# Down weights of sorted expert tiles read at register addresses by TensorE instead of from a copy

**Profiler page.** One profiled execution on the slowest core, in us unless ns is written; L12 is line 12 of the kernel. 1 busy time (PEld: TensorE's weight loads), 2 busy tenths in 40 slices (PEclk: granted clock), 3 DMA queues, 4 the chain that ended last, 5 costly groups with the idle time before them and its releaser, 6 DMA issues.

```text
span 177.6 us, 2649 instructions
## 1 busy us (share of the span) xinstructions
PE 146.2 (82%) x854; PEld 104.6 (59%) x854; DVE 93.1 (52%) x310; ACT 81.9 (46%) x149; POOL 77.2 (43%) x104
## 2 busy tenths in 40 slices
PE   0779996857999642599898899989939999999991
PEld 0525452535548422254698888946839897747771
DVE  0873799874599964038978026143305342222923
ACT  3336578676466741520777934634124161343230
POOL 1676989245006778720771000337777000673000
PEclk9999999998799998555999999999987999999999
DMA  5999920000000159719219835034999352411101
GB/s 159 254 355 347 344 78 2 4 2 0 0 0 30 50 207 358 279 46 279 90 44 333 288 136 162 4 103 125 316 366 334 135 191 83 172 46 44 59 0 59
DMA packets 26701, 26.12 MB, mean 147 GB/s; under 512 B 1984, under 2 KB 20032, under 8 KB 26688
## 3 DMA queue, kind: packets, MB, share of 16 engines
q1 hardware_dynamic: 24720, 22.42, 38.1%
q0 software_dynamic: 1536, 3.15, 5.3%
q10 hardware_dynamic: 432, 0.40, 1.5%
HBM read 8.40 MB, written 7.60 MB: 90 GB/s over the span
## 4 chain that ended last, share of the span: by engine, by line
PE 55%; issue 12%; DVE 11%; POOL 10%; ACT 7%; DMA 2%; DVEq 0%; ACTq 0%; POOLq 0%
PE y L812 10%; PE hid L787 10%; PE hid L799 9%; PE y L822 8%; POOL xs L416 6%; DVE rowsum L618 3%; PE turn_b L858 2%; PE sc_a L871 2%; PE sc_b L871 2%; DMA xin<-in_x 2%; PE y L769 2%; POOL rstd L378 2%; DVE stats L556 1%; PE sc_a L907 1%; PE turn_a L871 1%
## 5 line engine op out<-in xcount | busy, mean ns | idle before, releaser
L477 ACT ACTIVATE silu<-hid 128x512 f32<-128x512 f32 (+1 forms) x44 | 25.2, 587 | 33.0 <-PE hid L787 19.7
L416 POOL DMA_INDIRECT xs<-xn,row_of x24 | 23.7, 987 | 25.1 <-DVE row_of L692 18.2
L426 POOL DMA_INDIRECT yg<-ys,row_of x24 | 22.8, 950 | 26.1 <-DMA ys<-xg 19.4
L812 PEld LDWEIGHTS y<-wall,silu 128*128 128x128 f32 x192 | 22.4, 192 | 2.9 <-issue 2.9
L799 PE MATMUL hid<-xgt,wt 128*128 128x128 f32 x152 | 20.3, 291 | 3.9 <-issue 2.7
L812 PE MATMUL y<-wall,silu 128*128 128x128 f32 x192 | 22.4, 275 | 0.0
L787 PE MATMUL hid<-x2c,wall 128*128 128x512 f32 x48 | 22.4, 606 | 0.0
L799 PEld LDWEIGHTS hid<-xgt,wt 128*128 128x128 f32 x152 | 19.1, 204 | 5.0 <-issue 4.4
L706 DVE COPY xg<-y 128x512 f32<-128x512 f32 (+1 forms) x10 | 6.6, 664 | 22.7 <-PE y L822 22.7
L732 DVE SCALAR_TENSOR_TENSOR x<-y,comb,x 128x128 f32<-128x128 f32 x32 | 9.0, 345 | 18.2 <-PE y L812 18.1
L822 PE MATMUL y<-wt,silu 128*128 128x128 f32 x152 | 18.0, 275 | 0.0
(11 more groups left out here) (140 smaller groups left out, 218.7 us busy)
## 6 DMA issues: line engine op xcount, KB each, us to landing
wt<-wall SPq DMA_DIRECT2D x38, 256.0 KB, 3.3
xg<-xs SPq DMA_DIRECT2D x8, 256.0 KB, 4.2
ys<-xg SPq DMA_DIRECT2D x8, 256.0 KB, 2.9
xs<-blank SPq DMA_DIRECT2D x1, 1472.0 KB, 10.6
wall<-in_w_up_t SPq DMA_DIRECT2D x1, 1152.0 KB, 10.5
wall<-in_w_down_t SPq DMA_DIRECT2D x1, 1152.0 KB, 13.1
xin<-in_x SPq DMA_DIRECT2D x4, 256.0 KB, 6.5
out<-x SPq DMA_DIRECT2D x4, 256.0 KB, 2.2
```

Of the source, the lines that this page charges most:

```text
L416: nc.gpsimd.indirect_dma_start(xs[g], bass.IndirectOffsetOnAxis(ap=row_of[g][:, n:n + 1], axis=0), xn2[:, b, j], None).then_inc(rows_sent[ ...
L426: nc.gpsimd.indirect_dma_start(yg[:, SORTED.index(b), c, j], None, ys[g], bass.IndirectOffsetOnAxis(ap=row_of[g][:, n:n + 1], axis=0)).the ...
L477: nc.scalar.activation(silu[:, n % 2, half, 0:w], hid[half][:, 0:w], ACT.Silu).then_inc(silu_ready, 1)
L812: last = nc.tensor.matmul(y[k % 2][:, j * D:(j + 1) * D], silu[:, n % 2, c, j * P:(j + 1) * P], wall[:, e, F + c * P:F + (c + 1) * P], sta ...
```

**Timings so far.**

- Time, median of 3: 180.06 us (178.65 to 181.55)
- Profiled execution, own time / span of its profile: 179.44 / 177.6 us
- TensorE matmul busy: 146.2 us, 82%
- Mean granted clock of TensorE: 0.942

**Computes.**

```python
h = jnp.einsum('td,efd->tef', xt, w_up)            # F = 256
y = jnp.einsum('tef,edf->ted', jax.nn.silu(h), w_down)
out = jnp.einsum('ted,te->td', y, combine)         # combine: weights of the two best experts, else 0
hs = jnp.einsum('td,sfd->tsf', xt, shared_w_up)
out = out + jnp.einsum('tsf,sdf->td', jax.nn.silu(hs), shared_w_down)
```

**Change tried.**

`wt` and its transfers hold the up weights alone. TensorE reads the values of `tile_w` into its own registers, in front of the first up half of each group, and the down products read `wall` at the address in the register plus a constant.

```diff
-        wt = sb("wt", [P, WRING, QUAD, 2 * F])
+        wt = sb("wt", [P, WRING, QUAD, F])
...
-                    sp.dma_start(wt[:, n % WRING, i], experts[:, bass.ds(starts[t], 2 * F)]).then_inc(in_wt[n], 16)
+                    sp.dma_start(wt[:, n % WRING, i], experts[:, bass.ds(starts[t], F)]).then_inc(in_wt[n], 16)
...
         @block.tensor
         def _(pe):
+            experts = wall[:, 1:NE].rearrange("p e f -> p (e f)")
...
+            starts = {}
+
+            def load_starts(g):
+                pe.wait_ge(tile_ready, g + 1)
+                starts[g] = nc.values_load_multi_w_load_instructions(tile_w[g][0:1, 0:TILES[g]], engines=[mybir.EngineType.PE],
+                                                                     min_val=0, max_val=(E - 1) * 2 * F)[1]
+
             def quad_up(k):
                 n = QUAD_NO[k]
+                if ITEMS[k][2] == 0:
+                    load_starts(ITEMS[k][1])
+                st = starts[ITEMS[k][1]]
                 count = len(quad_tiles(*ITEMS[k][1:]))
...
                         last = nc.tensor.matmul(y[k % 2][:, i * D:(i + 1) * D], silu[:, n % 2, i // 2, at:at + P],
-                                                wt[:, QUAD_NO[k] % WRING, i, F + c * P:F + (c + 1) * P],
+                                                experts[:, bass.ds(starts[ITEMS[k][1]][QUAD * ITEMS[k][2] + i] + F + c * P, P)],
                                                 start=(c == 0), stop=(c == FC - 1))
```

**Outcome.** Change in run time: +7.1%.

| | before | after |
|---|---|---|
| Time, median of 4 | 179.36 us (178.49 to 181.55) | 192.86 us (190.6 to 193.89) |
| Ratio | | 1.0714, 95% interval 1.0656 to 1.0773 |
| Profiled execution, own time / span | 179.44 / 177.6 us | 193.89 / 192.1 us |
| Mean granted clock of TensorE | 0.942 | 0.902 |

A forecast was written before the change was run, and what follows sets the result against it. The prediction took in-order TensorE to set the end from about 86 us. Its terms, 6.8 + 2.5 - 2 + 2 + 1, summed to about 10 us more, so 190 us, range 184 to 199 us.

The forecast's parts named there:

- the chain which ended last runs nearly all on TensorE from 86 us on: TensorE, after about 86 us: busy 28.6 of the last 31 us, in order, so time before a quad delays everything behind.
- The fetch delays group 0's first up product by 6.8 us and group 1's by 2.5 us.: TensorE, ahead of each group's first up product: table load plus in-order bounds checks, 6.8 us later and 2.5 us lost.
- Smaller copies cannot help while the fetch ends later.: The 38 weight copies, halved from 256 to 128 KB: no gain while the address fetch ends later than they do.
- About 2 us of the delay is absorbed by short waits that follow.: ScalarE and VectorE, behind group 0's delay: short waits there should take up some 2 us of it.
- The lower clock costs 2 us.: TensorE's passes after a longer idle stretch: a lowered clock should cost 1 to 3 us more, counted as 2.
- Address sums expose 1 us.: The 76 down products: register sums ahead of each, mostly hidden by two 275 ns passes, with 1 us exposed.
- The rival that was named: TensorE's sequencer hides the fetch beneath queued work, smaller copies end group 1's 2.5 us wait: 178 us; faster by over 2%: 0.03.

**Why the prediction was right, and which terms were off.**

**The main cause.** TensorE's in-order work stops for the fetch of the tile addresses, and it is the checks of the values' bounds that make it long: 146 + 18 ns recorded for each of 38 values, about 0.30 us with the gaps (9.1 us for a fetch of 23 values, less 2.3 us of load; 6.6 us for 15, less 2.1). With those checks alone left out, the changed kernel took 179.33 us against 180.67 before, within 1.3% of it (ratio 0.9935, 0.9876 to 0.9993) instead of 7.1% slower. With the checked fetch alone added to the old kernel, its values unused, it took 193.73 against 180.67, 7.8% slower.

**Where the time went, by the timelines.** The turns are products that transpose a quad's rows just ahead of its first up product. From the last turns to the first down product of group 0 took 5.63 us before, 13.63 after; in group 1 it took 8.58 before, 12.76 after. Between the two, from group 0's first down product to the last turns of group 1, it is 38.61 us in both. So 8.00 + 4.18 = 12.2 us, and the measured ratio makes 12.8 of 179.36.

| From the last turns to the first down product, us | group 0 | group 1 |
|---|---|---|
| before | 5.63 | 8.58 |
| changed | 13.63 | 12.76 |
| checked fetch alone added | 13.62 | 13.37 |
| changed, checks left out | 5.64 | 7.59 |
| half-size copies, fixed addresses | 5.64 | 5.11 |

The kernel of the last row has no fetch on TensorE and takes the down weights of a tile from a fixed expert, not its own.

The span of the profile grew by 2.3 us more, in a stretch that the change does not reach: from 42 to 54 us the granted clock was 0.86 in the profile before and 0.57 after, and 0.50 to 0.72 in the four other kernels, with fetch or without (0.57 with fixed addresses). It comes without the fetch as well, and the mean clock of the old kernel alone lay anywhere from 0.921 to 0.940 over 13 executions, so it is not laid to the change.

**The forecast of a slower kernel, 190 us with a range of 184 to 199, held** (192.86 us). Its mechanism was right: the same fetch of the addresses, load and bounds checks in order, priced where SyncE already did it (8.1 us for 23 values, 5.6 us for 15), stands in TensorE's path. One reading behind it was too strong, that the chain which ended last runs nearly all on TensorE from 86 us on: between 85.5 and 99.5 us of the old profile some 8.7 us of that chain's pieces are on ScalarE and VectorE. The delay still went through whole, as the third term shows. The terms:

- *The fetch delays group 0's first up product by 6.8 us and group 1's by 2.5 us.* Measured: 6.0 and 3.5 us. The load of group 0 began at 85.3 us, while the turns ran only from 87.09: the sequencer read about 1.8 us ahead, so part of the load was hidden. The Trainium skill, in Perfetto Trace Analysis, section Sequencer Loop, says that the sequencer pushes engine instructions into a queue and starts executing a control instruction itself; the trace agrees, by those 1.8 us. On the other hand a fetch took 9.1 us (85.3 to 94.39) and 6.6 us (139.3 to 145.93) on TensorE, where 8.1 and 5.6 were taken from SyncE: one microsecond more each.
- *Smaller copies cannot help while the fetch ends later.* Right: the weights of group 1 landed at 141.22 us, and the up products began at 145.93. With the fetch left out and the down products at fixed addresses the same copies do help, 178.23 us against 180.67.
- *About 2 us of the delay is absorbed by short waits that follow.* Wrong: nothing behind group 0's first quad was. The waits there, on a silu (0.51 us) and on the copy of a down result (0.62 us), are as long after as before, since each is for work that starts behind the delayed up products. The copy, for one, stands in VectorE's order behind two row sums of the softmax, and ScalarE, in its own order, makes their input only after the silu of that quad: from that silu's start to the copy's it is 3.77 us before (90.66 to 94.43) and after (100.92 to 104.69). So the waits move with the delay. Only the wait inside the first quad went, 0.44 us on a silu, and that under its slower passes; the next term counts it.
- *The lower clock costs 2 us.* Mis-sized a little: after the idle of 6.3 us the granted clock was 0.50 from 96 to 100 us, the 1.2 GHz level, and group 0's up half took 2.0 us longer (its 32 passes 2.4 us, less the wait of 0.44 us that they covered); in group 1, where the old kernel had a dip of its own, 0.7 us more. Together 2.7 us. The Trainium skill, in TensorE: Matmul & The Clock Gate, Part 1, says that the array runs at 1.2 or 2.4 GHz by how busy it was of late, and that the point of the change varies from run to run. The trace agrees: 0.50 is the lower level, and in the stretch at 42 us, which the change does not reach, the clock was anywhere from 0.50 to 0.86.
- *Address sums expose 1 us.* Wrong: nothing was exposed. 76 sums of 46 ns went beneath passes of 2 x 275 ns, with no idle ahead of the down products.

The absorbed waits and the clock made the forecast 2.7 us too low (2 + 0.7), the two delays another 0.2 us (9.5 against 9.3), and the sums made it 1 us too high. From the 10.3 us that the terms add up to this leads to the 12.2 us of the timelines. The error of the sums in part hid the others, so the total came out a little closer than its terms: that much is luck.

**The rival that was named** was that the sequencer reads ahead and hides the fetch, while smaller copies end the wait in group 1, which gives 178 us. It does read ahead, but by 1.8 us, and the fetch of group 0 took 9.1. Once the checks were left out, the load of 2.3 us was hidden: group 0's up product followed its turns after 1.29 us, as before (1.28).

**What stays open.** Group 1 of the kernel without checks began its up products at 135.34 us, with the weights landed at 134.86 and its load ended at about 135.1 (133.0 + 2.13); which of the two held it was not taken apart. Some 2.5 us (7.59 against 5.11) separate it in that stretch from the kernel with fixed addresses, 1.5 of them from the lower clock in the up half. That profile is of an execution 3 us above its median, and the medians are 1.1 us apart (179.33 against 178.23), with intervals of the ratios that just overlap. Whether an unchecked load in front of group 1 still costs something is therefore not shown. Why a check takes 0.30 us on TensorE where 164 ns are recorded, and 0.26 on SyncE, is open too.

**What to carry to other kernels.**

Price a read of run-time values on an engine as one load plus a check for every value, and look where it stands in that engine's order: ahead of the work of the engine that sets the end, each checked value here cost about 0.30 us, and the idle also lowered TensorE's clock, so where the producer already clamps the values the check can be left out. An address summed from a register in front of two 275 ns passes was free; do not count a wait as slack that takes up a delay, if what it waits for starts from the delayed work itself.

**What the runs showed of the hardware that was not expected.**

- The same load of 15 values on TensorE took 2.06 and 2.13 us in the two kernels with half-size copies (272 and 277 GB/s in that stretch) and 3.22 us with full ones (368 GB/s); three single samples, so a hint.
- How long TensorE stood idle did not tell when its clock would fall. With 0.72 us of idle ahead of the 32 up passes of group 1 (fixed addresses) the clock stayed at 1.00 and they took 3.93 us, with 1.16 us (registers loaded at the start) it stayed at 1.00 too and they took 3.99; with 1.69 us (checks left out) it fell to 0.50 in part of them and they took 5.44. These are single profiles, the last of an execution of 182.41 us, 3 us above its median, so this too is a hint. The windows of the latter kernel, PEclk being the third number from the right:

```profile
133.00:135.00 2.00, 0.63 (x4) 0.41 (x4) 0.00 (x0) 0.82 (x2) 1.39 (x3) 1.00 0.91 277
135.00:137.00 2.00, 1.66 (x10) 1.69 (x11) 0.88 (x4) 0.08 (x1) 1.70 (x2) 0.73 0.89 272
137.00:139.00 2.00, 2.00 (x11) 2.00 (x11) 1.42 (x5) 0.89 (x2) 1.39 (x3) 0.50 0.53 167
139.00:141.00 2.00, 2.00 (x19) 2.00 (x18) 0.00 (x0) 1.00 (x3) 1.49 (x2) 0.92 0.27 64
```

Here the idle stretch itself still shows 1.00 and the fall comes with the passes behind it, so a short wait can be paid for after it has ended. It was not so everywhere: in the changed kernel the clock held 1.00 for nearly five of the 6.27 us and fell while TensorE still stood idle, and in the old kernel it was 0.80 from 131 to 132 us, within an idle stretch of 2.51 us that ended at 132.20. The changed kernel in group 0's idle:

```profile
92.00:93.00 1.00, 0.00 (x0) 0.00 (x0) 1.00 (x2) 0.00 (x0) 0.69 (x2) 1.00 0.16 66
93.00:94.00 1.00, 0.00 (x0) 0.00 (x0) 0.22 (x1) 0.00 (x0) 0.70 (x2) 0.59 0.00 0
```
